# Multi-head stage of a graph network: inputs one chunk ahead, rows turned into the first ratio bank, values of graphs 2 and 3 first

**Profile.** How to read it: one execution, slowest core, us unless ns; L and a number is a source line. 1 busy time by engine, 2 the same in 40 slices (tenths; PEclk the granted TensorE clock), 3 DMA queues, 4 the chain that set the end, 5 groups by cost and what they waited for, 6 DMA issues and landing times.

```text
span 1224.3 us, 41293 instructions
## 1 busy us (share of the span) xinstructions
PE 1127.3 (92%) x16156; PEld 984.7 (80%) x16156; DVE 781.3 (64%) x1908; ACT 743.7 (61%) x1766; POOL 426.7 (35%) x641
## 2 busy tenths in 40 slices
PE   5799999999999899999999999978888888869998
PEld 5588888888888788998998998966667777658886
DVE  6676777777677745545445445456556665558886
ACT  2577767777776645445445446465656656548986
POOL 2532111211121012312212213225566555567664
PEclk9799999999999999999999999998778877779999
DMA  8020100110000000000000000000000000002112
GB/s 224 1 71 29 54 28 28 28 53 28 28 20 12 2 1 1 1 1 0 0 0 0 0 0 0 1 20 21 17 17 9 17 17 10 3 2 70 62 57 86
DMA packets 41736, 31.18 MB, mean 25 GB/s; under 512 B 5280, under 2 KB 41376, under 8 KB 41632
## 3 DMA queue, kind: packets, MB, share of 16 engines
q1 hardware_dynamic: 36736, 28.84, 7.5%
q10 hardware_dynamic: 4896, 0.80, 0.6%
HBM read 21.25 MB, written 8.39 MB: 24 GB/s over the span
## 4 chain that ended last, share of the span: by engine, by line
PE 71%; ACT 9%; DVE 8%; issue 6%; POOL 3%; ACTq 1%; DVEq 1%; DMA 0%; POOLq 0%
PE BK L1320 5%; PE BK L1198 5%; PE BK L1197 5%; PE BK L1196 5%; PE BK L1404 5%; PE BK L1405 5%; PE BK L1406 5%; PE BK L1294 4%; PE F L1196 4%; PE BK L1306 4%; PE F L1221 3%; PE F L1197 3%; PE F L1198 3%; PE BK L1287 3%; ACT xn L1005 2%
## 5 line engine op out<-in xcount | busy, mean ns | idle before, releaser
L862 POOL TENSOR_TENSOR ve<-mv,eps_l 128x4 f32<-128x4 f32 x64 | 15.1, 236 | 533.0 <-DVE mv L300 533.0
L1066 ACT ACTIVATE gf<-BK,bcol 128x512 f32<-128x512 f32 x128 | 88.1, 688 | 178.6 <-PE BK L1198 167.8
L985 ACT ACTIVATE e_sb<-BK,nmx 128x128 f32<-128x128 f32 x512 | 141.4, 402 | 28.5 <-DVE nmx L460 28.5
L1404 PE MATMUL BK<-wf_hi,gh 128*128 128x256 f32 x512 | 142.9, 279 | 0.0
L1405 PE MATMUL BK<-wf_hi,gl 128*128 128x256 f32 x512 | 141.6, 277 | 0.0
L1406 PE MATMUL BK<-wf_lo,gh 128*128 128x256 f32 x512 | 141.5, 276 | 0.0
L553 DVE TENSOR_TENSOR gl<-gf,gh 128x512 fp32r<-128x512 f32 x128 | 93.9, 734 | 64.2 <-ACT gh L1067 62.0
L466 DVE TENSOR_TENSOR pt_sb<-BK,ft 128x512 f32<-128x512 f32 x128 | 85.4, 687 | 66.8 <-PE BK L1294 65.3
L1005 ACT ACTIVATE xn<-x_all,neg_mr,rstd 128x256 f32 (+1 forms) x188 | 99.6, 602 | 24.0 <-POOL neg_mr L871 24.0
L614 DVE SCALAR_TENSOR_TENSOR pp<-BK,gt_all 128x512 f32<-128x512 f32 x128 | 82.5, 678 | 34.3 <-PE BK L1454 31.8
L567 DVE TENSOR_TENSOR x_all<-BK,x_all 128x256 f32 (+1 forms) x64 | 27.2, 425 | 117.0 <-PE BK L1406 117.0
(11 more groups left out here) (211 smaller groups left out, 3060.5 us busy)
## 6 DMA issues: line engine op xcount, KB each, us to landing
x_all<-in_x_dram SPq DMA_DIRECT2D x16, 512.0 KB, 4.4
adj_in<-in_adj_dram SPq DMA_DIRECT2D x32, 256.0 KB, 2.8
out_dram<-y SPq DMA_DIRECT2D x16, 512.0 KB, 2.9
s_wf<-in_L_gnn_Wf_dram SPq DMA_DIRECT2D x2, 1024.0 KB, 11.1
s_w<-in_L_gnn_W_dram SPq DMA_DIRECT2D x2, 256.0 KB, 7.6
s_wq<-in_L_gnn_Wq_dram SPq DMA_DIRECT2D x1, 256.0 KB, 3.6
s_wk<-in_L_gnn_Wk_dram SPq DMA_DIRECT2D x1, 256.0 KB, 4.1
s_wv<-in_L_gnn_Wv_dram SPq DMA_DIRECT2D x1, 256.0 KB, 4.6
```

The costliest lines, as they stand in the source:

```text
L985: e = act.activation(e_sb[:, j, :], LE[:, r, q, :], ACT.Exp, bias=nmx[:, j:j + 1], scale=1.0)
L1404: pe.matmul(dst, gh[:, f, n], hi[:, f, :], start=(f == 0), stop=False)
```

**Timings so far.**

| | before |
|---|---|
| median of 3 runs | 1226.5 us (1225.91 to 1226.75) |
| profiled execution: its own time | 1226.1 us |
| profiled execution: span | 1224.3 us |
| mean granted TensorE clock | 0.946 of full speed |
| TensorE matmul busy | 1127.3 us (92%) |
| VectorE busy | 781.3 us (64%) |
| ScalarE busy | 743.7 us (61%) |
| GpSimd busy | 426.7 us (35%) |

**Task.**

```python
def graph_attention(x, bias, W, a_src, a_dst):
    B, N, D = x.shape
    H, Dh = a_src.shape
    h = jnp.einsum('bnd,dhk->bhnk', x, W.reshape(D, H, Dh))
    s = jnp.einsum('bhnk,hk->bhn', h, a_src)
    t = jnp.einsum('bhnk,hk->bhn', h, a_dst)
    e = jax.nn.leaky_relu(s[:, :, :, None] + t[:, :, None, :], ALPHA)
    e = e + bias[:, None, :, :]
    attn = jax.nn.softmax(e, axis=-1)
    out = jnp.einsum('bhij,bhjk->bhik', attn, h)
    return out.transpose(0, 2, 1, 3).reshape(B, N, H * Dh)
attn_in = layer_norm(x, g1, b1)
attn = graph_attention(attn_in, bias, W1, a_src1, a_dst1) + x
attn_in2 = layer_norm(attn, g2, b2)
out = graph_attention(attn_in2, bias, W2, a_src2, a_dst2) + attn
```

**Modification.** In stage C the normalised inputs are turned and split one chunk ahead, with second buffers for xh, xl and row_c, and the statistics of a layer norm two chunks ahead. The turn of the next chunk follows when both value banks have been read, and before the heads 5 to 7. The turned rows of chunk i go into bank BK[0] once head 0 has been read and before the second set of ratios is made; the first inverse rows are made by VectorE in place of ScalarE. The values of graphs 2 and 3 (bank F[1]) are formed ahead of those of graphs 0 and 1. The last step of stage C does this for the first chunk of stage D. Declarations of semaphores are left out below.

```diff
-        row_c = o("row_c", [P, W4])
+        row_c = [o(f"row_c{r}", [P, W4]) for r in range(2)]
...
-            def row_limits(i):
+            def row_limits(i, par):
                 dve.wait_ge(r_e, i + 1)
-                wait_for(dve, r_q, i * 2)
-                dve.tensor_scalar(row_c[:], row_e[:], row_cap[:, 0:1], None, ALU.min).then_inc(r_c, 1)
+                wait_for(dve, r_q, i * 2 - 2)
+                dve.tensor_scalar(row_c[par][:], row_e[:], row_cap[:, 0:1], None, ALU.min).then_inc(r_c, 1)
+
+            def inverse_rows(i, par):
+                dve.wait_ge(r_c, i + 1)
+                wait_for(dve, r_q, i * 2 - 1)
+                for to, of in ((0, 64), (64, 0)):
+                    r = dve.tensor_scalar(inv[0][to:to + 64, :], row_c[par][of:of + 64, :], half_row[of:of + 64, 0:1], None, ALU.mult)
+                r.then_inc(r_inv[0], 1)
 
             def hb_out(e, par, n):
-                dve.wait_ge(c_h, e * 2 + n + 1)
+                dve.wait_ge(c_h, e * 2 + 2 - n)
                 dve.tensor_tensor(hb_view(par, 0)[:, 2 * n:2 * n + 2, :, 0:HD],
                                   F[n][:].rearrange("p (g h d) -> p g h d", g=2, h=H),
                                   bq_sb[par][:, 2 * n:2 * n + 2, 8:8 + H].unsqueeze(3).to_broadcast([P, 2, H, HD]),
                                   ALU.mult).then_inc(c_hb, 1)
 
-            def next_stats(i, graphs):
-
-                final = isinstance(i, int) and i == NC - 1
-                if graphs[0] == 0:
-                    dve.wait_ge(*((c_x, C_START + G) if final else (b_x, (i + 2) * G)))
-                for g in graphs:
-                    stats(i + CC + 1, 0 if final else i + 1, g)
+            def far_stats(i):
+
+                c = i + CC + 2
+                wraps = isinstance(i, int) and i >= NC - 2
+                nxt = i + 2 - NC if wraps else i + 2
+                dve.wait_ge(ln_mv, c * G)
+                if wraps:
+                    dve.wait_ge(c_x, C_START + (nxt + 1) * G)
+                for g in range(G):
+                    stats(c, nxt, g)
+
+            def lo_part(i, par):
+                for kt in range(KT):
+                    dve.wait_ge(ln_xh, (i + CC) * KT + kt + 1)
+                    dve.tensor_tensor(xld[par][:, kt, :], F[kt][:], xhd[par][:, kt, :].bitcast(F32), ALU.subtract).then_inc(ln_xl, 1)
 
             def c_scale(i, h):
 
 
             def c1_step(i, half, par):
                 back = not (isinstance(i, int) and i == 0)
+                row_minima(i)
                 if back:
                     c_scale(i - 1, 0)
+                row_shifts(i)
                 if back and not (isinstance(i, int) and i == 1):
                     c_recip(i - 2, par)
                 if back:
-                    c_scale(i - 1, 1)
-                    ln_lo(i + CC)
-                    c_scale(i - 1, 2)
-                    c_scale(i - 1, 3)
-                row_minima(i)
-                next_stats(i, (0, 1))
-                row_shifts(i)
-                next_stats(i, (2, 3))
-                dve.wait_ge(ln_st, (i + CC + 2) * G)
+                    for h in range(1, 4):
+                        c_scale(i - 1, h)
+                row_limits(i, par)
+                inverse_rows(i, par)
+                far_stats(i)
+                dve.wait_ge(ln_st, (i + CC + 3) * G)
+                dve.wait_ge(ln_nm, nm_count(i + CC + 1, CC))
+                dve.wait_ge(c_bq, i + 1)
+                hb_out(i, par, 1)
                 if back:
                     c_scale(i - 1, 4)
-                aggr(i + CC + 1)
-                row_limits(i)
-                if back:
                     c_scale(i - 1, 5)
+                hb_out(i, par, 0)
+                aggr(i + CC + 2)
+                if back:
                     c_scale(i - 1, 6)
                     c_scale(i - 1, 7)
-                dve.wait_ge(c_bq, i + 1)
-                hb_out(i, par, 0)
-                hb_out(i, par, 1)
+                lo_part(i + 1, 1 - par)
...
+            dve.wait_ge(ln_mv, (CC + 1) * G)
+            for g in range(G):
+                stats(CC + 1, 1, g)
+            dve.wait_ge(ln_st, (CC + 2) * G)
+            aggr(CC + 1)
             chunks(dve, c1_step)
...
-            d_lo(0, 0)
             dve.wait_ge(c_x, C_START + 3 * G)
-            for g in range(G):
-                stats(CD + 1, 1, g)
-            dve.wait_ge(ln_nm, nm_count(CD, CD))
-            dve.wait_ge(ln_st, (CD + 2) * G)
-            aggr(CD + 1)
...
+                    elif first == CC:
+                        pool.wait_ge(ln_xn, (i + CC + 2) * G)
+                        rstd_of(i + CC + 2, EPS[CC])
+                        neg_mean_of(i + CC + 2, CC)
...
+                if first == CC:
+                    pool.wait_ge(ln_xn, (CC + 1) * G)
+                    rstd_of(CC + 1, EPS[CC])
+                    neg_mean_of(CC + 1, CC)
                 chunks(pool, norms)
                 if first == CC:
                     residual_share(NC - 2, NC % 2)
                     residual_sum(NC - 2)
-                    pool.wait_ge(ln_xn, (CD + 1) * G)
-                    rstd_of(CD + 1, EPS[CD])
-                    neg_mean_of(CD + 1, CD)
...
                     c_out_copy(i - 2, par, 2)
-                if back:
-                    ln_hi(i + CC)
+                normalise(i, CC, range(G))
+                far_minima(i)
                 act.wait_ge(adj_t, i + NC + 1)
                 act.activation(gt_all[:, bass.ds(i * W4, W4)], F[0][:], ACT.Exp).then_inc(c_gt, 1)
+                row_exps(i)
+                bq_out(i, par, 0)
                 if back:
                     c_out_copy(i - 1, 1 - par, 0)
-                far_minima(i)
-                row_exps(i)
-                inverse_rows(i, 0)
-                bq_out(i, par, 0)
+                inverse_rows(i, par)
+                hi_part(i + 1, 1 - par)
                 if back:
                     c_out_copy(i - 1, 1 - par, 1)
-                normalise(i, CC, range(G))
-                inverse_rows(i, 1)
+
+            def hi_part(i, par):
+                for kt in range(KT):
+                    act.wait_ge(ln_t, (i + CC) * KT + kt + 1)
+                    act.activation(xhd[par][:, kt, :], F[kt][:], ACT.Copy).then_inc(ln_xh, 1)
...
-            def inverse_rows(i, t):
+            def inverse_rows(i, par):
                 act.wait_ge(r_c, i + 1)
+                wait_for(act, r_q, i * 2)
                 for to, of in ((0, 64), (64, 0)):
-                    r = act.activation(inv[t][to:to + 64, :], row_c[of:of + 64, :], ACT.Copy, scale=half_row[of:of + 64, t:t + 1])
-                r.then_inc(r_inv, 1)
+                    r = act.activation(inv[1][to:to + 64, :], row_c[par][of:of + 64, :], ACT.Copy, scale=half_row[of:of + 64, 1:2])
+                r.then_inc(r_inv[1], 1)
...
-            d_hi(0, 0)
...
-            def c_turn(i, first):
-                c, e = i + first, i + (first - CC)
-                if isinstance(c, int) and c == CC:
-                    return
-
-                if first == CC or isinstance(i, int) and i == 0:
-                    wait_for(pe, c_hb, e * 2)
-                else:
-                    pe.wait_ge(ln_xl, c * KT)
-                ln_turn(c)
+            def c1_turn(i):
+
+                pe.wait_ge(c_hb, i * 2)
+                ln_turn(i + CC)
+
+            def c2_turn(i):
+                pe.wait_ge(ln_xl, (i + CD) * KT)
+                ln_turn(i + CD)
...
-            def row_turn(i):
+            def row_turn(i, par):
                 pe.wait_ge(r_c, i + 1)
-                wait_for(pe, c_pp, i * H - 3)
+                wait_for(pe, c_pp, (i - 1) * H + 1)
                 for g in range(G):
-                    r = pe.transpose(BK[:, 0, g * P:(g + 1) * P], row_c[:, g * P:(g + 1) * P], ident[:])
+                    r = pe.transpose(BK[:, 0, g * P:(g + 1) * P], row_c[par][:, g * P:(g + 1) * P], ident[:])
                 r.then_inc(r_t, 1)
...
-            def ratios(i, t):
-                pe.wait_ge(r_inv, i * 2 + t + 1)
-                pe.wait_ge(c_one, i + 1)
+            def ratios(i, par, t, turned):
+                pe.wait_ge(r_inv[t], i + 1)
+                pe.wait_ge(c_one, turned)
                 wait_for(pe, c_pp, i * H + 4 * t)
                 for g in range(G):
                     n = slice(g * P, (g + 1) * P)
                     for r in range(4):
                         rows = slice(r * 32, r * 32 + 4)
-                        m = pe.matmul(BK[:, r, n], inv[t][rows, n], row_c[rows, n], start=True, stop=True, tile_position=(r * 32, 0))
+                        m = pe.matmul(BK[:, r, n], inv[t][rows, n], row_c[par][rows, n], start=True, stop=True, tile_position=(r * 32, 0))
                 m.then_inc(r_q, 1)
...
-            def c_h_out(g):
-                r = tall(F[g // 2][:, (g % 2) * D:(g % 2 + 1) * D], "w1", g, g % 2 == 0)
+            def c_h_out(g, par):
```

(65 more changed lines are left out.)

**Predicted.** The prediction took TensorE's order of work, with two waits at each chunk's head, to set the multi-head stage's pace. Its sum was 1226.5 - 16.5 (chunks) - 1 (preamble against hand-over) = 1209 us, range 1188 to 1228.

**Effect.** Faster: a run takes 1.7% less time than it did.

The changed kernel takes 1205.0 us (median of 4 runs, 1204.2 to 1206.1) against 1226.6 us before. The ratio is 0.9826, with a 95% interval from 0.9809 to 0.9843: 1.7% less time. The profiled execution took 1204.7 us, with a span of 1202.9 us (before: 1224.3 us).

The account below looks back on a forecast made before the run.

Parts of the forecast that it names:

- The two head waits bound the stage, 1.86 us a chunk: Multi-head stage, head of each chunk: TensorE's order sets the pace, waiting 1.86 us for normalised inputs and the low half.
- 1.86 us go, 0.8 us come back, with the clock about where it is: 1.1 us a chunk, 16.5 us: Multi-head stage: both head waits go, 0.8 us returns as waits for VectorE, clock about unchanged; 16.5 us saved over 15 chunks.
- VectorE gets 0.9 us a chunk more and stays below the period: Multi-head stage: two half-height inverse-row products add some 0.9 us; VectorE busy 11.5 us a chunk, below the 17.16 us period.
- The preamble costs 1 to 2 us: Ahead of the first chunk: four statistics of rows and their aggregates cost 1 to 2 us.
- The hand-over to the last stage saves about as much and 1 us more: Hand-over to the last stage: saves about what the new preamble costs (1 to 2 us) and 1 us more.
- the case that ends near 1190 us: Multi-head stage: if TensorE's clock rises as the gaps close, the kernel ends near 1190 us.
- The rival of the forecast: Multi-head stage: low-half-to-ratios chain closes once a chunk at lower clock; chunks grow 0.5 us, giving 1234 us; slower had chance 0.15.

**Why the prediction was right in its time and wrong in its cause.**

The forecast was 1209 us with a range of 1188 to 1228 us. The kernel took 1205.0 us. The main cause of the gain is TensorE's clock. The old order had two waits close together at the head of each chunk, on the mean 0.66 us for the normalised inputs and 1.19 us for the low half, and behind them TensorE worked at its lower level (1.2 GHz of 2.4 GHz). With the change the granted clock rose from 0.81 to 0.94 of full speed, taken from the first to the last turn of the rows in the stage. With the order left as it was and only the two waits filled with 15 idle turns a chunk (turns of a constant that nothing reads), the kernel took 1204.0 us, at a clock of 0.99. With the same turns put where TensorE works anyway, it took 1250.3 us at 0.80 to 0.84.

- "The two head waits bound the stage, 1.86 us a chunk": right as a place, wrong as a price. They were not what was saved. TensorE's waits summed to 2.5 us a chunk before and to 2.4 us after, only shorter and spread out.
- "1.86 us go, 0.8 us come back, with the clock about where it is: 1.1 us a chunk, 16.5 us": this is the step that failed. What came back as other waits is not 0.8 but 1.7 us: the waits of the changed kernel are 33.5 us in 14 chunks, and the smaller ones of before were 9.2 us. The gain came by the clock, which the sum had at no change. Over all 15 chunks it was 16.95 - 15.40 = 1.55 us a chunk, 23.2 us. In the 12 inner chunks a chunk fell from 17.08 to 15.61 us, by 1.47 us, and three terms make this up. Filling the old waits alone took 17.08 - 15.55 = 1.53 us from a chunk, at a clock of 1.00 there. At full clock the new order is shorter by 15.55 - 15.19 = 0.36 us. The lower stretch that is left in every second chunk gives 15.61 - 15.19 = 0.42 us back: 1.53 + 0.36 - 0.42 = 1.47 us. The 15.19 us are four chunks at full clock of the changed kernel with its own waits filled; as a whole that kernel took 1214.6 us, with 16.7 us of it for two halts of TensorE. The forecast named a rising clock only as the case that ends near 1190 us.
- "VectorE gets 0.9 us a chunk more and stays below the period": under-sized, but harmless. An inverse product takes 0.67 us on the mean, so two take 1.33 us, and the row limit grew from 0.46 to 0.82 us, together 1.7 us. With both sets of inverse rows back on ScalarE the kernel took 1205.1 us. The order of the values gave nothing of the gain either: with the values of graphs 0 and 1 first again it took 1201.0 us. The place of the row turn was not tried alone.
- "The preamble costs 1 to 2 us": too small. The first turn of the rows comes 7.2 us later. The four statistics and their aggregates put off the row minimum by 1.3 us (802.12 against 800.78 us). A larger part is that ScalarE's list has the normalisation of the next chunk first, which waits for GpSimd and then runs 2.08 us, so that the row minimum, ready at 802.8 us, is taken up at 806.37 us. This adds 3.5 us (4.25 us from the start of the row minimum to its use by ScalarE, where it was 0.73 us). TensorE waits 8.61 us for its first values. The rest, 2.4 us, is in the main that these values, at the lower clock, now stand ahead of the turn of the rows. The timeline of the changed kernel's first chunk:

```profile
802.12 0.66 DVE L581 TENSOR_REDUCE row_mn<-F 128x4 f32<-128x512 f32 x1
...
803.98 0.20 POOL L885 TENSOR_TENSOR neg_mr<-zero_g,ve 128x4 f32<-128x4 f32 x1
...
804.26 2.08 ACT L1024 ACTIVATE xn<-x_all,neg_mr,rstd 128x256 f32<-128x256 f32 x4 [14.24 <-issue]
806.37 0.79 ACT L1119 ACTIVATE far_mx<-row_mn,cb,far_row 64x4 f32<-64x4 f32 x2
...
809.22 0.58 PE L1234 MATMUL F<-w_hi,xh 128*128 128x256 f32 x1 [8.61 <-ACT row_e L1127]
```

- "The hand-over to the last stage saves about as much and 1 us more", that is 2 to 3 us: 1.3 us were saved up to the first statistics of the last stage and 4.1 us in the stage, 5.4 us together. In its first two chunks TensorE's wait of 1.55 us for normalised inputs is gone, and its longest wait, for GpSimd's `rp`, fell from 4.52 to 3.16 us.
- The sum of the traces: 7.2 - 23.2 - 1.3 - 4.1 = -21.4 us, where the forecast had -17.5. The chunks' gain was forecast 6.7 us too small and that of the last stage about 3 us too small, but the cost of the preamble was also too small, by 5 to 6 us. So it was in part luck that the total came out near: errors offset each other, and the largest term had another cause.

The rival of the forecast, that the chain from low half to ratios closes at the lower clock and chunks grow, didn't come about: the statistics run at 0.40 us each. What it feared was seen in a kernel where the turn was put back late under the otherwise new order: 1294.8 us, with a wait of 3.71 us for the exponentials in a chunk.

The Trainium skill, page "TensorE: Matmul & The Clock Gate", section "HAM oscillation — how this bites in real kernels", describes waits that drop the engine to its lower clock anew in each turn of a loop. This trace agrees: the first statistics product behind the waits took 0.63 us in each of 15 chunks, and a few products later it was down to 0.39 to 0.52 us in 14 of them. The waits here are about 1 us each, and those of the page's example 3 to 5 us.

**What to carry to other kernels.**

Where the clock row falls in a stage in which TensorE is busy most of the time (7 and 8 here, at a busy row of 8), price a wait not by its length alone but also by the work behind it that runs at the lower clock: here two waits of 1.86 us a chunk brought 1.5 us of slower work with them. Put a few idle turns into the waits, in a bank that no other engine touches at that time, before reordering a stage: that small edit took 23.2 us from the kernel here (1227.14 to 1203.95 us) and tells how much of a gain is the clock. Look in its trace for new halts: 17 idle turns a chunk in the changed kernel brought two of over 4 us. Where an input is taken ahead of its chunk, look at each engine's first step too: work for the next chunk listed first delays the current one, here by 3.5 us at the start of the stage.

**What the runs showed of the hardware that was not expected.**

VectorE's row limit takes nearly twice its time when GpSimd works beside it. It took 0.45 to 0.49 us in each of the 16 chunks before. In the changed kernel it takes 0.86 to 0.89 us in the last 13 chunks, where it starts while GpSimd multiplies attention by reciprocals (L937):

```profile
931.75 2.70 POOL L937 TENSOR_TENSOR atc<-o_sb,crec 128x256 f32<-128x256 f32 x4
932.35 0.86 DVE L592 TENSOR_SCALAR row_c<-row_e,row_cap 128x512 f32<-128x512 f32 x1
933.34 1.39 DVE L598 TENSOR_SCALAR inv<-row_c,half_row 64x512 f32<-64x512 f32 x2
```

In the first two chunks, ahead of GpSimd's first product of this kind at 838.1 us, it took 0.49 us. The Trainium skill, page "SBUF — State Buffer", section "Who interferes with whom", names `tensor_scalar` among the VectorE operations that can need the port pair shared with GpSimd, which one of them holds for a whole instruction. The rows agree with it: 0.86 us beside GpSimd, 0.49 us alone. GpSimd's product itself took 0.70 us on the mean after and 0.62 us before.

The two halts of over 4 us in the changed kernel with filled waits were also not expected. TensorE waited for nothing that the profile shows, packets of the instruction queue stand with both, and the clock was at its lower level behind each, where the products of the statistics took 0.63 us. Together they cost 16.7 us.
